# Three stage orders for each engine in the attention phase, and two tiles of the squared adjacency formed inside the GRU

## The chip, the cores and the metric

The kernel runs on one core of a Trainium2 chip. The metric is the device time of one execution in microseconds (us). A core has a matrix engine (TensorE, PE in the rows), a vector engine (VectorE, DVE), a scalar engine (ScalarE, ACT), GpSimd (POOL) and a queue engine for transfers (SyncE, SP). Each runs its own list of instructions in order; semaphores tie the lists together.

## The reference

The input is x with 16 graphs of 512 nodes and 128 features, and one sparse adjacency of 512x512 for all graphs. Four layers follow each other, each with a residual and a layer norm:

```python
x = _layernorm(x + gnn_0(x))   # five steps of a gated recurrent unit (GRU) over adj
x = _layernorm(x + gnn_1(x))   # attention over the neighbours, softmax, elu
x = _layernorm(x + gnn_2(x))   # Chebyshev: x, adj x, adj^2 x, adj^3 x times weights
x = _layernorm(x + gnn_3(x))   # pair scores, normalised over all pairs, leaky, softmax over columns
...
def step(h, _):
    m_in = jnp.einsum('nm,bmd->bnd', in_matrix, h)
    ...
    z = jax.nn.sigmoid(av @ w3_w.T + w3_b + u3)
    r = jax.nn.sigmoid(av @ w4_w.T + w4_b + u3)
    hv = jnp.tanh(av @ w5_w.T + w5_b + (r * h @ u5_w.T + u5_b))
    h = (1.0 - z) * h + z * hv
```

## The kernel before, in words

The work has two phases. Every operation is on tiles of 128 partitions, and a graph is 4 such tiles (NT = 4).

**The GRU.** Four graphs (slots s = 0 to 3) go together through five steps, and four groups of four graphs follow each other: 80 slots in all. `slots` writes for each engine one list of stages with a lead, so that in slot s the message product of slot s+3 (`messages`), the gate sums of s+2 (`z_sum`, `candidate_part`, `r_sum`), the candidate sum of s+1 and the turn of the new state of s (`to_natural`) stand together. In the last step of the last group, stages that would belong to a slot past the end are left out, so less and less work is left for the matrix engine: `to_natural` waits for the state that the vector engine updates.

**The attention phase.** From about 549 us on each graph b goes through some 60 stages: `x1_turn`, `project`, `near_row` (the matrix engine), `scores`, `shifts` (vector), `line_exps` (ScalarE, two exponentials for each of 4 rows), `probabilities` (vector), `prob_turns`, `prob_turn_2`, `prob_turn_3`, `attend` (matrix), `scaled_rows`, `elu_*`, a norm (moments on the vector engine, a power on POOL, `normalise` on the vector engine), `x2_high` and `x2_low` (the split of x2 in two parts on ScalarE and POOL), `x2_turn`, `once` (adjacency times x2), `weigh`, `twice` (squared adjacency times the result), a norm, `pair_terms`, `pair_means`, `pair_spread`, `pair_sums`, `pair_variance`, `column_terms`, `normed`, `edge_scores`, `leaky`, `edge_exp`, `shares`, `gather`, `sigmoid`, `sigmoid_residual` and the last norm. `ticks` gives every engine one list of (stage, lag); in tick t the stage works on graph t - lag, if there is one. A list is the same in all ticks, so in ticks 0 to 3 and after tick 15 it holds gaps where stages have no graph. Nothing but these lists and the semaphores decides when a stage runs. `last_group` brings the first norm of graphs 13 to 15 into ticks 0 to 2.

**The squared adjacency.** `adj_square` forms its 4 tiles of 128x512, four float32 matmuls each, over the two PSUM banks C0 and C1: tiles 0 and 1 in tick 1, tiles 2 and 3 in tick 2. `adj2_rows` copies them to SBUF, and `twice(0)` in tick 4 is the first to read them.

The lines that the rows name: L328 is four transposes (`to_natural`, `x1_turn`, `x2_turn`), L368 to L370 and L313 to L315 the gate and candidate sums, L320 to L323 `once` and `messages`, L433 `adj_square`, L451 `near_row`, L460 `project`, L465 the turns of probabilities, L489 `attend`, L515 and L517 `weigh`, L529 `twice`, L539 `pair_means`, L553 `pair_sums`, L560 `gather`; on the vector engine L971 `scores`, L981 to L986 `shifts`, L825 to L840 moments, L865 `normalise`, L1032 `pair_spread`, L1042 `pair_variance`. A float32 matmul shows as two records.

Of the kernel before, what the change touches and what calls it, by code (L numbers as in the profile page):

```python
# [6 lines left out]

# [10 lines left out]
P = 128  # L18
# [34 lines left out]
def build(nc, x_nat, x_tr, adj_nat, adj_tr, keep_pack, temp_pack, out):  # L53
    _, B, NT, D = x_nat.shape
# [6 lines left out]
    with ExitStack() as ctx:  # L61
# [193 lines left out]
        def ticks(eng, order):  # L255

            def tick(t, odd):
                for stage, lag, *args in order:  # L260
                    b = t - lag
                    if 0 <= b < B:
                        turn[0] = (odd + lag) % 2
                        stage(b, *args)
            deepest = max(lag for stage, lag, *args in order)
            for t in range(B + deepest):
                tick(t, t % 2)
# [40 lines left out]
        def _(pe):  # L308
# [105 lines left out]
            def to_natural(slot):  # L414
                wait(pe, h_ready, slot.q + 1)
                wait(pe, hN_lo_ready, S + slot.q - 1)
                if not (slot.final and slot.s >= 2):
                    wait(pe, hN_hi_ready, S + slot.q - 1)
                transposes(ps_t[slot.i], hT[slot.s]).then_inc(h_turned, 1)

            slots(pe, ((messages, 3), (to_natural, 0), (z_sum, 2), (candidate_sum, 1), (candidate_part, 2),
                       (state_part, 3), (r_sum, 2)))

            def adj_square(b):

                for j in (2 * b, 2 * b + 1) if isinstance(b, int) and b < 2 else ():
                    if j == 0:
                        pe.wait_ge(adjN_loaded, 16)
                        pe.wait_ge(hN_lo_ready, SLOTS + S)
                    if j >= 2:  # L430
                        pe.wait_ge(adj2_copied, j - 1)
                    for q in range(NT):
                        last = mm((C0, C1)[j % 2][:, :], edge[:, q, j * P:(j + 1) * P], adjT[:, q, :],  # L433
                                  start=(q == 0), stop=(q == NT - 1))
                    last.then_inc(adj2_ready, 1)
# [120 lines left out]
            def gather(b):  # L556
                wait(pe, shares_ready, b + 1)
                for i in range(NT):
# [5 lines left out]
            ticks(pe, ((twice, 4), (prob_turn_3, 2), (project, 1), (attend, 2, 0), (near_row, 1),  # L564
                   (gather, 5), (once, 3), (pair_means, 4), (x2_turn, 3), (attend, 2, 1),
                   (pair_sums, 4), (pair_row, 4), (attend, 2, 2), (attend, 2, 3),
                   (adj_square, 1), (x1_turn, 0), (weigh, 3), (prob_turns, 1), (prob_turn_2, 1)))
# [3 lines left out]
        def _(act):  # L571
# [54 lines left out]

            def adj2_rows(b):
                for j in (2 * b, 2 * b + 1) if isinstance(b, int) and b < 2 else ():
                    act.wait_ge(adj2_ready, j + 1)
                    copy(adj2T[:, j, :], (C0, C1)[j % 2][:, :]).then_inc(adj2_copied, 1)  # L630
# [88 lines left out]
            def sigmoid(b):  # L719
# [4 lines left out]
            ticks(act, ((line_exps, 1, 1), (u_cols, 3), (x2_cols, 3), (line_exps, 1, 2), (line_exps, 1, 3),  # L724
                   (normed, 4, 0), (normed, 4, 1), (elu_exp, 2), (normed, 4, 2), (x1_cols, 0),
                   (normed, 4, 3), (g_rows, 3), (prob_cols, 1, 0), (prob_cols, 1, 1),
                   (prob_cols, 1, 2), (edge_exp, 4, 0), (edge_exp, 4, 1), (edge_exp, 4, 2),
                   (edge_exp, 4, 3), (prob_cols, 1, 3), (projected, 0), (shares, 4),
                   (x2_high, 2), (normalise, 5, 3), (adj2_rows, 1), (sigmoid, 4),
                   (line_exps, 0, 0)))  # L730


        @block.vector
        def _(dve):
# [353 lines left out]
            def sigmoid_residual(b):  # L1088
# [4 lines left out]
            ticks(dve, ((last_group, 1, 1), (pair_terms, 4, 0), (pair_terms, 4, 1), (probabilities, 1, 0),  # L1093
                   (last_group, 1, 2), (sigmoid_residual, 5), (pair_spread, 4),
                   (probabilities, 1, 1), (pair_variance, 4), (moments_of, 5, 3),
# [80 lines left out]
```

## Time and profile before

| what | value |
| --- | --- |
| time, median of 3 runs | 973.37 us (971.96 to 973.77) |
| time of the profiled execution | 972.01 us |
| its span, first to last instruction | 970.2 us |
| mean granted clock of the matrix engine | 0.979 of full |
| busy: PE, PE weight loads, DVE, ACT, POOL | 94%, 81%, 86%, 69%, 10% |
| last turn of the GRU starts | 549.10 us |
| first scores of graphs 0, 4, 15 start | 555.76, 628.89, 877.43 us |

Times in the profile count from the first instruction. A group's columns are the start (or the busy time), the duration, the engine, the line, the operation, what it writes and reads, and in brackets how long the engine had been idle before it and what ended that. An idle engine costs nothing by itself; it costs when the one that waits is on the way to the end.

### The profile page before, as it was taken

Reading aid. Unit: us, or ns where it says so; the run is one execution under the profiler, and the core shown is the slowest. Engines: PE = TensorE matmul, PEld = TensorE weight load, DVE = VectorE, ACT = ScalarE, POOL = GpSimd, SP = SyncE. Lnnn points to the kernel's source line nnn. Section 1 sums busy time; section 2 is a strip of 40 time slices with the busy share of each in tenths; the row PEclk is TensorE's granted clock in tenths of the full one; section 3 lists DMA queues with packets and bytes.
Section 4 is the critical chain, followed back from the end, with each engine's and each line's share of the span. In section 5 each row is a group of like instructions: output and inputs, shape, how many; then the busy total and the mean of one; then the engine's idle time right before and its main releaser. Section 6 shows DMA issues by size and latency. Waiting matters only on the chain.

```text
span 970.2 us, 16288 instructions
## 1 busy us (share of the span) xinstructions
PE 916.7 (94%) x5230; PEld 789.5 (81%) x5230; DVE 837.5 (86%) x2525; ACT 672.3 (69%) x1241; POOL 95.5 (10%) x100
## 2 busy tenths in 40 slices
PE   8999999999999999999999698899999999999872
PEld 6888888888888888888888458899999999998862
DVE  6888888888888888888888675999999999999873
ACT  5666666666666666666666275788888888888654
POOL 0000000000000000000000001222222222222310
PEclk9999999999999999999999699999999999999996
DMA  9000000000010000000000000000000000000000
GB/s 343 10 0 1 0 22 22 1 0 0 0 44 0 0 0 0 22 22 1 0 0 0 1 0 1 1 2 23 12 12 13 13 12 12 12 12 12 12 23 22
DMA packets 6823, 16.55 MB, mean 17 GB/s; under 512 B 752, under 2 KB 752, under 8 KB 6256
## 3 DMA queue, kind: packets, MB, share of 16 engines
q1 hardware_dynamic: 6768, 15.87, 4.5%
q8 instruction: 28, 0.46, 0.2%
q14 instruction: 27, 0.22, 0.1%
HBM read 11.67 MB, written 4.19 MB: 16 GB/s over the span
## 4 chain that ended last, share of the span: by engine, by line
PE 60%; DVE 30%; issue 5%; ACT 3%; DMA 1%; POOL 0%; POOLq 0%; SPq 0%; ACTq 0%; DVEq 0%
PE bank L323 8%; PE bank L320 8%; PE bank L321 8%; PE bank L368 6%; PE bank L370 6%; PE bank L369 6%; PE bank L328 4%; PE bank L313 4%; PE bank L315 4%; PE bank L314 4%; DVE edge L1081 3%; DVE stats L825 3%; DVE state L992 3%; DVE state L971 3%; DVE edge L1066 3%
## 5 line engine op out<-in xcount | busy, mean ns | idle before, releaser
L320 PE MATMUL bank<-adjT_hi,hN 128*128 128x512 f32 x380 | 150.9, 397 | 4.7 <-issue 4.7
L321 PE MATMUL bank<-adjT_lo,hN 128*128 128x512 f32 x380 | 149.7, 394 | 0.0
L1112 POOL TENSOR_TENSOR rstd<-var_eps,minus_half 128x4 f32<-128x4 f32 x64 | 66.0, 1032 | 756.9 <-DVE var_eps L840 735.7
L602 ACT ACTIVATE work<-bank,bias_r 128x512 f32<-128x512 f32 x80 | 55.2, 690 | 108.4 <-PE bank L370 108.4
L323 PE MATMUL bank<-adjT_hi,hN 128*128 128x512 f32 x380 | 102.5, 392 | 0.0
L320 PEld LDWEIGHTS bank<-adjT_hi,hN 128*128 128x128 f32 x380 | 72.2, 190 | 19.7 <-issue 5.1
L323 PEld LDWEIGHTS bank<-adjT_hi,hN 128*128 128x128 f32 x380 | 72.0, 190 | 15.4
L321 PEld LDWEIGHTS bank<-adjT_lo,hN 128*128 128x128 f32 x380 | 72.2, 190 | 14.7
L573 ACT ACTIVATE mT_hi<-bank 128x512 fp32r<-128x512 f32 x80 | 47.9, 599 | 51.2 <-PE bank L323 51.2
L560 PE MATMUL bank<-yN,edge 128*128 128x128 f32 x512 | 63.5, 284 | 20.5 <-ACT yN L716 20.4
L560 PEld LDWEIGHTS bank<-yN,edge 128*128 128x128 f32 x512 | 60.4, 197 | 24.2 <-ACT yN L716 24.2
L939 DVE TENSOR_TENSOR work<-work,state 128x512 f32<-128x512 f32 x80 | 55.4, 692 | 27.8 <-ACT work L611 27.8
L368 PE MATMUL bank<-mT_hi,w_hi 128*128 128x512 f32 x160 | 69.6, 435 | 0.0
L740 DVE TENSOR_TENSOR hN<-bank,hN 128x512 fp32r<-128x512 f32 x64 | 44.3, 692 | 27.7 <-ACT hN L573 27.7
L489 PE MATMUL bank<-gatN,work 128*128 128x128 f32 x512 | 65.5, 277 | 0.8 <-ACT work L573 0.8
L573 ACT ACTIVATE parts<-work 128x512 fp32r<-128x512 f32 x80 | 50.7, 633 | 20.0 <-DVE work L930 20.0
L370 PE MATMUL bank<-mT_lo,w_hi 128*128 128x512 f32 x160 | 63.1, 394 | 0.0
L369 PE MATMUL bank<-mT_hi,w_lo 128*128 128x512 f32 x160 | 62.9, 393 | 0.0
L740 DVE TENSOR_TENSOR parts<-work,parts 128x512 fp32r<-128x512 f32 x80 | 55.4, 692 | 8.6 <-ACT parts L573 0.9
L529 PE MATMUL bank<-gN,adj2T 128*128 128x128 f32 x512 | 60.0, 275 | 2.5 <-ACT gN L573 2.5
L489 PEld LDWEIGHTS bank<-gatN,work 128*128 128x128 f32 x512 | 60.7, 192 | 1.1 <-ACT work L573 1.1
L529 PEld LDWEIGHTS bank<-gN,adj2T 128*128 128x128 f32 x512 | 58.4, 192 | 3.3 <-ACT gN L573 3.3
(171 smaller groups left out, 2330.6 us busy)
## 6 DMA issues: line engine op xcount, KB each, us to landing
state<-x_tr SPq DMA_DIRECT2D x16, 256.0 KB, 2.7
out<-x_all SPq DMA_DIRECT2D x16, 256.0 KB, 2.0
x_all<-x_nat SPq DMA_DIRECT2D x3, 1024.0 KB, 13.6
x_all<-x_nat SPq DMA_DIRECT2D x4, 256.0 KB, 7.1
adjT<-adj_tr SPq DMA_DIRECT2D x4, 256.0 KB, 6.0
edge<-adj_nat SPq DMA_DIRECT2D x1, 1024.0 KB, 9.7
work<-temp_pack SPq DMA_DIRECT2D x1, 512.0 KB, 7.3
work<-temp_pack SPq DMA_DIRECT2D x1, 384.0 KB, 6.9
```

Source lines behind the costliest of these rows:

```text
L320: mm(psum, xN_hi[:, j, :], aT_hi[:, j, :], start=(j == 0), stop=False)
L321: mm(psum, xN_hi[:, j, :], aT_lo[:, j, :], start=False, stop=False)
L323: last = mm(psum, xN_lo[:, j, :], aT_hi[:, j, :], start=False, stop=(j == NT - 1))
L368: mm(psum, wt_hi, mv_hi, start=start, stop=False, skip_group_check=True)
L369: mm(psum, wt_lo, mv_hi, start=False, stop=False, skip_group_check=True)
L370: return mm(psum, wt_hi, mv_lo, start=False, stop=stop, skip_group_check=True)
L489: last = mm(A0[:, i * D:(i + 1) * D], probT[:, j, i * P:(i + 1) * P], of_graph(gatN)[:, j, 0:D], start=(j == 0), stop=(j == NT - 1))
L529: last = mm(psum, adj2T[:, j, t * P:(t + 1) * P], gN[:, j, :], start=False, stop=(j == NT - 1), skip_group_check=True)
L560: last = mm(C0[:, i * D:(i + 1) * D], edge[:, j, i * P:(i + 1) * P], yN[:, j, :], start=(j == 0), stop=(j == NT - 1))
L573: return nc.scalar.activation(dst, src, ACT.Copy)
L740: return tt(dst, whole, hi.bitcast(F32), ALU.subtract)
L1112: nc.gpsimd.tensor_tensor(rstd[i][:, :], var_eps[i][:, :], minus_half[:, :], ALU.pow).then_inc(rstd_ready[i], 1)
```

## The change

`ticks` takes three lists for each engine, an opening one for ticks 0 to 3, the one of before for ticks 4 to 12 and a closing one from tick 13 on. A stage keeps count of the graphs that it has begun. If its lag falls from one list to the next, it makes up for the missed graphs in one tick; if it rises, it skips a tick. So each stage still sees every graph once, in order.

Tiles 0 and 1 of the squared adjacency move into the last step of the last group of the GRU, in pieces of 2, 2, 3 and 1 matmuls behind the other work of slots 0 to 3, into the banks A0 and A1 (the GRU's message banks). ScalarE copies both before its first tick. Tiles 2 and 3 stay in C0 and C1, now behind `near_row(0)`. `project` waits for two copies, since it writes A1, and `x1_turn` for the projection of the graph before.

```diff
+        STEADY, CLOSING = 4, 13
+        def ticks(eng, opening, steady, closing):
+            begun = collections.Counter()
+            for t in range(B + 9):
+                order = opening if t < STEADY else steady if t < CLOSING else closing
                 for stage, lag, *args in order:
-                    b = t - lag
-                    if 0 <= b < B:
-                        turn[0] = (odd + lag) % 2
+                    while begun[stage, *args] <= min(t - lag, B - 1):
+                        b = begun[stage, *args]
+                        begun[stage, *args] += 1
+                        turn[0] = b % 2
                         stage(b, *args)
...
+            def square_tile(j, psum, parts_of):
+                for q in parts_of:
+                    last = mm(psum[:, :], edge[:, q, j * P:(j + 1) * P], adjT[:, q, :],
+                              start=(q == 0), stop=(q == NT - 1))
+                if q == NT - 1:
+                    last.then_inc(adj2_ready, 1)
+
+            def early_square(slot):
+                if not slot.final:
+                    return
+                if slot.s == 0:
+                    pe.wait_ge(adjN_loaded, 16)
+                    pe.wait_ge(m_lo_ready, SLOTS - 1)
+                    square_tile(0, A0, range(0, 2))
+                if slot.s == 1:
+                    square_tile(0, A0, range(2, NT))
+                if slot.s == 2:
+                    pe.wait_ge(m_lo_ready, SLOTS)
+                    square_tile(1, A1, range(0, 3))
+                if slot.s == 3:
+                    square_tile(1, A1, range(3, NT))
...
-                       (state_part, 3), (r_sum, 2)))
+                       (state_part, 3), (r_sum, 2), (early_square, 0)))
             def adj_square(b):
...
+                for j in (2, 3) if b == 0 else ():
+                    if j == 2:
                         pe.wait_ge(hN_lo_ready, SLOTS + S)
...
+                    square_tile(j, (C0, C1)[j % 2], range(NT))
...
             def x1_turn(b):
                 wait(pe, x1_done, b + 2)
                 wait(pe, u_copied, b - 2)
+                wait(pe, projection_copied, b)
...
             def project(b):
...
+                wait(pe, adj2_copied, 2)
...
+            ticks(pe, ((attend, 2, 3), (pair_means, 4), (weigh, 3), (pair_row, 6), (x1_turn, 0),
...
+                  ((attend, 4, 2), (x1_turn, 2), (attend, 4, 3), (weigh, 5), (prob_turns, 3),
...
+            for j in range(2):
+                square_rows(j, (A0, A1)[j])
```

The matrix engine, end of the last GRU step and tick 0 before: the turn of slot 2's state, the candidate sum of slot 3, the turn of slot 3, then `x1_turn`, `project` and `near_row` of graph 0, and two tiles of squares.

```order
L328 MATMUL bank<-keep,state 128x128 x4
L313 MATMUL bank<-parts,u_hi 128x512
L314 MATMUL bank<-parts,u_lo 128x512
L315 MATMUL bank<-parts,u_hi 128x512
L328 MATMUL bank<-keep,state 128x128 x4
L328 MATMUL bank<-keep,x_all 128x128 x4
L460 MATMUL bank<-w_ext,x1T 128x130 x4
L451 MATMUL bank<-keep,gatN 128x128 x4
L433 MATMUL bank<-adjT,edge 128x512 x8
```

The same place after the change (line numbers are the changed kernel's, L330 for L328, L425 for L433, L480 for L460, L470 for L451).

```order
L425 MATMUL bank<-adjT,edge 128x512 x2
L330 MATMUL bank<-keep,state 128x128 x4
L315 MATMUL bank<-parts,u_hi 128x512
L316 MATMUL bank<-parts,u_lo 128x512
L317 MATMUL bank<-parts,u_hi 128x512
L425 MATMUL bank<-adjT,edge 128x512 x3
L330 MATMUL bank<-keep,state 128x128 x4
L425 MATMUL bank<-adjT,edge 128x512
L330 MATMUL bank<-keep,x_all 128x128 x4
L480 MATMUL bank<-w_ext,x1T 128x130 x4
L470 MATMUL bank<-keep,gatN 128x128 x4
L425 MATMUL bank<-adjT,edge 128x512 x8
```

Pieces of 2 (one more stands ahead of these rows), 3 and 1 matmuls are new; the last stands between the last turn and `x1_turn(0)`. The 8 behind `near_row` are tiles 2 and 3.

The matrix engine, from the last attends of tick 2 to `once(0)` before.

```order
L489 MATMUL bank<-gatN,work 128x128 x12
L433 MATMUL bank<-adjT,edge 128x512 x8
L328 MATMUL bank<-keep,x_all 128x128 x4
L465 MATMUL bank<-keep,state 128x128 x16
L460 MATMUL bank<-w_ext,x1T 128x130 x4
L489 MATMUL bank<-gatN,work 128x128 x4
L451 MATMUL bank<-keep,gatN 128x128 x4
L320 MATMUL bank<-adjT_hi,hN 128x512
```

The same place after (L509 is `attend`, L485 the turns, L322 `once`).

```order
L509 MATMUL bank<-gatN,work 128x128 x12
L330 MATMUL bank<-keep,x_all 128x128 x4
L485 MATMUL bank<-keep,state 128x128 x16
L480 MATMUL bank<-w_ext,x1T 128x130 x4
L509 MATMUL bank<-gatN,work 128x128 x4
L470 MATMUL bank<-keep,gatN 128x128 x4
L509 MATMUL bank<-gatN,work 128x128 x4
L330 MATMUL bank<-keep,x2N 128x128 x4
L322 MATMUL bank<-adjT_hi,hN 128x512
```

Two tiles of squares are gone ahead of `x1_turn(2)`, and one `attend` and `x2_turn(0)` have moved ahead of `once(0)`.

The vector engine, last graph, `pair_spread` to `column_terms` before.

```order
L1091 TENSOR_TENSOR x4pre<-sgN,work 128x512
L1032 TENSOR_REDUCE pq_mean<-bank 128x2
L1034 TENSOR_TENSOR pq_dev<-pq_cols,pq_mean 128x8
L1037 SCALAR_TENSOR_TENSOR pq_dev,pq_squares<-pq_dev 128x8
L1042 TENSOR_SCALAR e_var<-bank 128x1
L825 BN_STATS stats<-x4pre 128x6 x4
L833 BN_AGGR moments<-stats 128x2 x4
L840 TENSOR_SCALAR var_eps<-moments 128x4
L1059 TENSOR_SCALAR c_norm<-pq_dev,pq_mean,e_rstd 128x4
```

The same place after (48 is to be added to each line number).

```order
L1080 TENSOR_REDUCE pq_mean<-bank 128x2
L1082 TENSOR_TENSOR pq_dev<-pq_cols,pq_mean 128x8
L1085 SCALAR_TENSOR_TENSOR pq_dev,pq_squares<-pq_dev 128x8
L1090 TENSOR_SCALAR e_var<-bank 128x1
L1139 TENSOR_TENSOR x4pre<-sgN,work 128x512
L1107 TENSOR_SCALAR c_norm<-pq_dev,pq_mean,e_rstd 128x4
L1109 TENSOR_SCALAR c_one<-c_norm 128x4
L873 BN_STATS stats<-x4pre 128x6 x4
```

The residual behind the sigmoid now stands behind the variance, and the moments behind the column terms.

## Rows read from the trace of the kernel before

**Rows 1.** The page, part 1: busy us, share of the span, instructions.

```profile
PE 916.7 (94%) x5230; PEld 789.5 (81%) x5230; DVE 837.5 (86%) x2525; ACT 672.3 (69%) x1241; POOL 95.5 (10%) x100
```

**Rows 2.** Timeline of DVE, first instruction of scores: graphs 0 to 4 and 15.

```profile
555.76 0.69 DVE L971 CUSTOM_DVE_ANT_0 state<-bank,mask 128x512 f32<-128x512 f32 x1 [3.42 <-PE bank L451]
...
569.97 0.69 DVE L971 CUSTOM_DVE_ANT_0 state<-bank,mask 128x512 f32<-128x512 f32 x1 [2.41 <-PE bank L451]
...
585.25 0.68 DVE L971 CUSTOM_DVE_ANT_0 state<-bank,mask 128x512 f32<-128x512 f32 x1
...
606.68 0.69 DVE L971 CUSTOM_DVE_ANT_0 state<-bank,mask 128x512 f32<-128x512 f32 x1 [0.17 <-PE bank L451]
...
628.89 0.69 DVE L971 CUSTOM_DVE_ANT_0 state<-bank,mask 128x512 f32<-128x512 f32 x1
...
877.43 0.69 DVE L971 CUSTOM_DVE_ANT_0 state<-bank,mask 128x512 f32<-128x512 f32 x1
```

**Rows 3.** Timeline of PE, last GRU step and first chain.

```profile
530.74 0.48 PE L368 MATMUL bank<-mT_hi,w_hi 128*128 128x512 f32 x1
...
532.91 0.39 PE L368 MATMUL bank<-parts,u_hi 128*128 128x512 f32 x1
...
536.54 0.75 PE L328 MATMUL bank<-keep,state 128*128 128x128 f32 x4 [2.11 <-DVE state L947]
536.95 0.77 PE L368 MATMUL bank<-mT_hi,w_hi 128*128 128x512 f32 x1
...
540.69 0.40 PE L368 MATMUL bank<-mT_hi,w_hi 128*128 128x512 f32 x1
...
545.51 0.63 PE L315 MATMUL bank<-parts,u_hi 128*128 128x512 f32 x1
...
549.10 1.11 PE L328 MATMUL bank<-keep,state 128*128 128x128 f32 x4 [2.96 <-DVE state L947]
...
551.75 2.10 PE L460 MATMUL bank<-w_ext,x1T 128*128 128x130 f32 x8 [0.69 <-ACT x1T L573]
```

**Rows 4.** Timeline of PE, ticks 1 to 3.

```profile
564.99 1.53 PE L465 MATMUL bank<-keep,state 128*128 128x128 f32 x12 [1.04 <-DVE state L992]
...
572.45 7.03 PE L433 MATMUL bank<-adjT,edge 128*128 128x512 f32 x16
...
582.17 1.13 PE L460 MATMUL bank<-w_ext,x1T 128*128 128x130 f32 x8
...
584.06 0.65 PE L451 MATMUL bank<-keep,gatN 128*128 128x128 f32 x4
587.45 0.47 PE L320 MATMUL bank<-adjT_hi,hN 128*128 128x512 f32 x1 [2.74 <-issue]
...
591.85 0.60 PE L328 MATMUL bank<-keep,x2N 128*128 128x128 f32 x4
592.29 2.84 PE L489 MATMUL bank<-gatN,work 128*128 128x128 f32 x24
```

**Rows 5.** Timeline of all engines, end of tick 3.

```profile
600.17 3.74 PE L529 MATMUL bank<-gN,adj2T 128*128 128x128 f32 x32
...
603.94 0.89 DVE L825 BATCH_NORM_STATS2 stats<-bank 128x6 f32<-128x128 f32 x4 [4.48 <-PE bank L529]
...
606.02 0.62 PE L451 MATMUL bank<-keep,gatN 128*128 128x128 f32 x4
...
611.08 0.15 DVE L986 SCALAR_TENSOR_TENSOR bias_s<-gatN,shift 128x4 f32<-128x4 f32 x1
```

**Rows 6.** Timeline of all engines, closing ticks.

```profile
905.70 0.17 DVE L1032 TENSOR_REDUCE pq_mean<-bank 128x2 f32<-128x8 f32 x1 [1.35 <-PE bank L539]
...
907.20 0.16 DVE L1042 TENSOR_SCALAR e_var<-bank 128x1 f32<-128x1 f32 x1 [0.93 <-PE bank L553]
...
955.83 5.92 PE L560 MATMUL bank<-yN,edge 128*128 128x128 f32 x32 [10.76 <-ACT yN L716]
```

More of the change, by code:

```diff
@@ L8 @@
+import collections
 from contextlib import ExitStack
@@ L562, in gather @@
                 last.then_inc(gathered_ready, 1)
-            ticks(pe, ((twice, 4), (prob_turn_3, 2), (project, 1), (attend, 2, 0), (near_row, 1),
+            ticks(pe, ((attend, 2, 3), (pair_means, 4), (weigh, 3), (pair_row, 6), (x1_turn, 0),
+                   (pair_sums, 6), (prob_turns, 1), (twice, 3), (prob_turn_2, 1),
+                   (prob_turn_3, 1), (project, 0), (attend, 1, 0), (near_row, 0), (attend, 1, 1),
+                   (x2_turn, 2), (once, 2), (attend, 1, 2), (adj_square, -1), (gather, 5)),
+                  ((twice, 4), (prob_turn_3, 2), (project, 1), (attend, 2, 0), (near_row, 1),
                    (gather, 5), (once, 3), (pair_means, 4), (x2_turn, 3), (attend, 2, 1),
                    (pair_sums, 4), (pair_row, 4), (attend, 2, 2), (attend, 2, 3),
-                   (adj_square, 1), (x1_turn, 0), (weigh, 3), (prob_turns, 1), (prob_turn_2, 1)))
+                   (adj_square, 1), (x1_turn, 0), (weigh, 3), (prob_turns, 1), (prob_turn_2, 1)),
+                  ((attend, 4, 2), (x1_turn, 2), (attend, 4, 3), (weigh, 5), (prob_turns, 3),
+                   (prob_turn_2, 3), (twice, 5), (prob_turn_3, 3), (project, 2), (attend, 3, 0),
+                   (adj_square, 0), (near_row, 2), (gather, 6), (once, 4), (pair_means, 5),
+                   (pair_row, 5), (x2_turn, 4), (pair_sums, 5), (attend, 3, 1)))
         @block.scalar
@@ L625, in _, with square_rows @@
                         (z_tanh, 2), (candidate_tanh, 1)))
+            def square_rows(j, psum):
+                act.wait_ge(adj2_ready, j + 1)
+                copy(adj2T[:, j, :], psum[:, :]).then_inc(adj2_copied, 1)
             def adj2_rows(b):
-                for j in (2 * b, 2 * b + 1) if isinstance(b, int) and b < 2 else ():
-                    act.wait_ge(adj2_ready, j + 1)
-                    copy(adj2T[:, j, :], (C0, C1)[j % 2][:, :]).then_inc(adj2_copied, 1)
+                for j in (2, 3) if b == 0 else ():
+                    square_rows(j, (C0, C1)[j % 2])
+            for j in range(2):
+                square_rows(j, (A0, A1)[j])
             def normalise(b, i):
@@ L1126, in _ @@
                 root(b, 0)
-            ticks(pool, ((root, 4, 2), (x2_low, 3), (pair_root, 4), (root, 5, 3), (root, 2, 1)))
+            ticks(pool, ((root, 5, 3), (pair_root, 6), (x2_low, 3), (root, 2, 1), (root, 3, 2)),
+                  ((root, 4, 2), (x2_low, 3), (pair_root, 4), (root, 5, 3), (root, 2, 1)),
+                  ((root, 3, 1), (root, 4, 2), (x2_low, 3), (pair_root, 4), (root, 5, 3)))
 def kernel(x, adj, L0_gnn_w3_w, L0_gnn_w3_b, L0_gnn_u3_w, L0_gnn_u3_b, L0_gnn_w4_w, L0_gnn_w4_b, L0_gnn_w5_w,
```

88 lines of the change are left out of this document (56 added, 32 removed).

## The prediction

> **What bounds the kernel now.** I read the page first. Over the whole span the matrix engine is busy 94% and the vector engine 86% [rows 1], so neither share alone says which one a change would shorten. The timeline of the vector engine says more. `scores` is the stage that opens a tick's last quarter, and its first instruction dates the ticks [rows 2]: graph 0 at 555.76, graph 1 at 569.97, graph 2 at 585.25, graph 3 at 606.68, graph 4 at 628.89, and graph 15 at 877.43. From graph 4 to graph 15 there are 11 ticks in 877.43 - 628.89 = 248.54 us, 22.59 us each, and in them the vector engine has no gap worth a name. There an order can only lose. The reader is to see where it does have gaps: 3.42 us before graph 0's scores, 2.41 before graph 1's, 4.48 before the third norm's statistics in tick 3 [rows 2, 5], and 1.35 and 0.93 in the closing [rows 6]. The change touches just these stretches, so I walk the opening chain from stage to stage, with the durations and the time from producer to consumer of rows 2 to 5, and ask of each wait which event ends it in the new order.
>
> **Term 1, the squares in the last GRU step and the first chain.** The squared adjacency has 4 tiles of 4 float32 matmuls, each shown as two records; 16 records, two tiles, took 7.03 us at the full clock [rows 4], so 0.88 us for one matmul. Tiles 0 and 1 now stand in the last step as 2, 2, 3 and 1 matmuls: 1.76, 1.76, 2.64 and 0.88 us. The first three stand ahead of a wait for a finished state: before the turn of slot 1 the matrix engine idles 2.11 us, before that of slot 3 2.96 us [rows 3], before slot 2's about as long. So three of the four are covered. The fourth stands between the last turn and `x1_turn(0)`, which starts the first chain, and costs 0.88.
>
> They also do something that the diff doesn't say. After the 2.11 us of idleness the matmuls of the z sum to the second candidate part (9 of them) run at the half clock, 1.2 GHz: 540.69 - 536.95 = 3.74 us against 532.91 - 530.74 = 2.17 us for the same nine one slot earlier, at 2.4 GHz [rows 3]. With 1.76 us of squares in it the gap is 0.3 us. I take it that the clock stays up: 1.57 us less on the matrix engine, 1.4 at slot 2's update, and 0.7 more at slot 3's, whose three candidate matmuls, which ended at 546.14, ran at half too. The last turn then starts at 549.10 - 2.1 = 547.0. From there at the full clock: a turn 0.60 for 1.11, and `project` 1.13 for 2.10 [rows 3, 4]. Before it took 6.66 us from 549.10 to the first scores at 555.76; I take 6.66 + 0.88 - 0.97 (`project`) - 3 times 0.46 (the turn, `x1_turn` and `near_row`, four transposes each) = 5.2, so scores(0) at 552.2. The norm of graph 13 now stands ahead of scores(0), and its reciprocal root comes at about 551.0, so it ends at 552.05: just hidden. ScalarE copies the two tiles between its last GRU stage and `x1_cols(0)`, where it was idle. **Gain 3.5.** Bounds: 4.0 with no cost of the fourth piece, and a loss of 3.9 if the clock is low (second part of the rivals).
>
> **Term 2, ticks 1 and 2.** Tick 1 keeps its limits: two tiles (now 2 and 3) still fill the matrix engine for 7.0 us behind `near_row(0)`, and the four probabilities come when ScalarE has run eight exponentials, as before. The time from scores(0) to scores(1), 14.21 us, stays. In tick 2 two tiles are gone from between `attend` and `x1_turn(2)`. Their 7.03 us [rows 4] cost nothing before: the matrix engine was waiting for graph 1's probabilities anyway. What they did was to keep it busy. Now it ends `x1_turn(2)` about 3.5 us after near_row(1) and waits some 6.2 us. After 2.74 us of idleness its matmuls ran at half: once(0) took 591.85 - 587.45 = 4.40 us [rows 4] where the full clock would give some 2.85 (twelve matmuls at the 0.24 of rows 3, where nine take 2.17), 1.55 more. A wait of 1.04 us left the clock up [rows 4]. So I charge the same 1.55 us to the chain from `prob_turns(1)` to `near_row(2)` (bounds: 0, and 4.2 if all its 4.9 us of turns, projection and attends double). On the other side moments and norm no longer set scores(2): the scaling and both ELU stages stand between the probabilities, and the vector engine is done 1.1 us before near_row(2). The probabilities end at scores(1) + 9.55, near_row(2) is ready 4.95 + 1.55 later and scores(2) starts 0.25 behind that, at +16.3, where it was 585.25 - 569.97 = 15.28. **Loss 1.0**, from 3.7 to a gain of 0.5.
>
> The Trainium skill, TensorE: Matmul & The Clock Gate, section HAM oscillation, has it that a kernel whose stages are shorter than the waits between them starts every stage at the half rate. By that rule rival 5 below would hold, and the sum would be 2.7 us where the row gives 5.4. This case's trace agrees with the page in that the half rate follows the 2.74 us of idleness at 587.45.
>
> **Term 3, tick 3.** Here most of the gain arises. Before, near_row(2) to near_row(3) took 606.02 - 584.06 = 21.96 us, in which the matrix engine idled 2.74 (once(0) stood in the next tick's list, behind nothing, and waited for the split of x2) and lost 1.55 to the clock. In the new order attend(1) and `x2_turn` stand before once(0) and fill that wait, so the same work takes 17.7. `twice(0)` moves ahead of the third probability turn. Counted from near_row(2): x2_turn 0.44, once 2.85, then what stood between the first attend and twice(0), 600.17 - 592.29 = 7.88, less one turn of 0.44, then twice 3.6 and 0.3 to the vector engine [rows 4, 5]: the third norm's statistics, whose wait was 4.48 us [rows 5], start at scores(2) + 14.5. Statistics and moments 1.4, norm 1.1 and norm 1.4 follow, scores at + 18.5, and the last instruction of the shifts starts at + 22.0. Before it was 611.08 - 585.25 = 25.8 [rows 2, 5]. **Gain 3.8**, bounds 2.5 and 4.6.
>
> **Term 4, tick 4.** From that instruction to scores(4) it was 628.89 - 611.08 = 17.8 us before. Now `pair_means` can't be hidden behind prior work, the matrix engine waits 0.9 in it; against this nothing is left of tick 3's backlog. I reach 18.0. **Loss 0.2**, give or take 0.6.
>
> **Term 5, steady and closing.** Ticks 5 to 12 have the order of before. In the closing order the full ticks (14 to 17) put sigmoid_residual behind pair_variance, and `x2_turn` and `pair_row` before `pair_sums`. What covered pq_mean's and e_var's arrival is gone: some 0.1 and 0.25 us a tick, 1.4 in four ticks at most; I take 0.7. In the light ticks the wait for pair_means (1.35, [rows 6]) is set by once, as before, and column_terms coming ahead of moments_of gains what the moments then take: nothing. The last gather, 5.92 us at half clock [rows 6], stays. **Loss 0.7**, from 2 to a gain of 1.
>
> **Sum.** 3.5 - 1.0 + 3.8 - 0.2 - 0.7 = 5.4 us. The profiled execution took 972.0 with a span of 970.2; I expect a span of 964.8 and a time of 966.6. The median of before is 973.4, 1.4 above its profiled execution, so the forecast is 973.4 - 5.4 = 968.0.
>
> **Rivals.**
> 1. *The clock falls nowhere new* in tick 2: term 2 is a gain of 0.5, the sum 6.9, the time 966.5. For it speaks that part of the half stretch may pass while the engine still idles; against, that the wait is over twice the one at 587.45.
> 2. *The squares run at half clock* and block the GRU's tail. Before, the candidate sum of slot 3 ran at half and ended at 546.1. Three matmuls at the half price (1.7 each, twice 0.88) would end at 551.2, where the last turn wants to start at 549.1: 2.1 late, and the fourth costs 1.75, with nothing gained. Term 1 becomes a loss of 3.9, the sum -2.0, the time 975.4: slower. It decides from the point where the clock at the second or third piece is half. Against it speaks that the first piece starts 0.23 us behind a row of matmuls at full clock, and that the gaps left (0.3, 0.5, 0.6) are below the 1.04 that left the clock up. The same page, section on a second failure mode, says that frequent short idle times between groups of matmuls can make the clock go up and down; this would be that case, and the trace of before doesn't show it.
> 3. *The opening gain is eaten*: tick 3 is bound by the vector engine or by ScalarE's exponentials, near_row(3) is early for nothing, term 3 only 1.5. The sum is 3.1, and with term 5 at its bound of 2 it is 1.8: the time 971.6, inside 0.2%.
> 4. *The closing order costs more*: x2_high now stands behind the four scaled copies of `normalise` on ScalarE, and once waits for what follows it. In a full tick I find the split of x2 ready hardly before once wants it; if each of six ticks loses 0.9, the sum is 5.4 + 0.7 - 5.4 = 0.7 and the time 972.7.
> 5. *Tick 2's whole chain runs at half*: 4.2 us for 1.55, the sum 2.7, the time 970.7. For it speaks the long wait, against it that once(0)'s own half stretch ended before once(0) did.
>
> **How the numbers follow.** My forecast and its neighbourhood 0.45, rival 1 0.20, rival 2 0.10, rival 3 0.08, rival 4 0.07, rival 5 0.10. A difference under 0.2% (1.9 us) can't be told from none here. The forecast has gains from 1.5 to 7, rival 1 from 5.5 to 8.5, rival 5 from 1.5 to 4: faster 0.43 + 0.20 + 0.09, and 0.01 of rival 4. Slower are rival 2 and 0.01 of rival 4, together 0.11, and the rest, 0.16, is the same. The range 964.8 to 973.0 leaves out rival 2 and the lower edge of rival 1, and takes in the rest.
>
> **What would show it.** Right: PE's records from 537 to 556 at 0.39 us (128x512, split) and 0.275 us (128x130), the first scores near 552.3, the second 14.2 later, the third 16.5 later with transposes at half speed before it, once(0) without idleness ahead of it, the fourth scores 18.5 after the third, and a wait for L549 (twice) below 1 us. Wrong: a half clock at 544 to 551, a start of the last turn after 549, a tick above 22.7 us between graphs 12 and 15, or a gap before the mean of the pair terms longer than 1.4.

## The result, and the profile after

The changed kernel takes 966.73 us (median of 4 runs, 965.65 to 967.69), the kernel before took 973.39 beside it (971.96 to 973.77): the ratio is 0.9936, with a 95% interval of 0.9923 to 0.9948. The forecast was 968.0, range 964.8 to 973.0. The profiled execution has a span of 963.9 us for 970.2, 6.3 less, and a mean granted clock of 0.988 for 0.979.

The page after, part 1 (busy us, share, instructions), answers to [rows 1]:

```profile
PE 911.8 (95%) x5230; PEld 785.4 (81%) x5230; DVE 837.9 (87%) x2525; ACT 671.9 (70%) x1241; POOL 101.5 (11%) x100
```

No engine has less to do; the matrix engine's 4.9 us less are matmuls that run at the full clock. The first scores instruction of each graph dates the ticks again (timeline of the vector engine after, graphs 0 to 4 and 15; compare [rows 2]):

```profile
552.48 0.69 DVE L1019 CUSTOM_DVE_ANT_0 state<-bank,mask 128x512 f32<-128x512 f32 x1 [0.27 <-PE bank L470]
...
566.65 0.69 DVE L1019 CUSTOM_DVE_ANT_0 state<-bank,mask 128x512 f32<-128x512 f32 x1 [3.51 <-PE bank L470]
...
583.23 0.69 DVE L1019 CUSTOM_DVE_ANT_0 state<-bank,mask 128x512 f32<-128x512 f32 x1 [2.62 <-PE bank L470]
...
601.67 0.69 DVE L1019 CUSTOM_DVE_ANT_0 state<-bank,mask 128x512 f32<-128x512 f32 x1
...
622.24 0.69 DVE L1019 CUSTOM_DVE_ANT_0 state<-bank,mask 128x512 f32<-128x512 f32 x1
...
870.94 0.68 DVE L1019 CUSTOM_DVE_ANT_0 state<-bank,mask 128x512 f32<-128x512 f32 x1
```

Graph 0 is 3.28 us earlier. Then the distances are 14.17, 16.58, 18.44 and 20.57 us, for 14.21, 15.28, 21.43 and 22.21 before. From graph 4 to graph 15 it is 248.70 for 248.54, and from there to the end 92.96 for 92.77. So all that was gained is gained before 622 us.

The last GRU step (timeline of the matrix engine after; L425 is a piece of a square tile, L330 four transposes, L480 `project`; compare [rows 3]):

```profile
536.89 0.66 PE L330 MATMUL bank<-keep,state 128*128 128x128 f32 x4 [0.39 <-DVE state L995]
...
542.41 0.66 PE L330 MATMUL bank<-keep,state 128*128 128x128 f32 x4 [0.39 <-DVE state L995]
...
544.06 2.74 PE L425 MATMUL bank<-adjT,edge 128*128 128x512 f32 x6
...
547.18 0.66 PE L330 MATMUL bank<-keep,state 128*128 128x128 f32 x4 [0.38 <-DVE state L995]
...
549.87 1.16 PE L480 MATMUL bank<-w_ext,x1T 128*128 128x130 f32 x8 [0.74 <-ACT x1T L601]
...
551.79 0.65 PE L470 MATMUL bank<-keep,gatN 128*128 128x128 f32 x4 [0.76 <-ACT gatN L601]
```

The turns take 0.66 for 1.11 and `project` 1.16 for 2.10. What the clock did shows in a view of two stretches, after and then before (stretch, length, busy times of PE, PE weight loads, DVE, ACT, POOL, then the granted clock as a share of 2.4 GHz, the DMA share and GB/s; the numbers of instructions are in brackets):

```profile
544.00:551.00 7.00, 5.88 (x25) 3.12 (x24) 4.92 (x17) 2.26 (x4) 0.95 (x1) 1.00 0.01 2
551.00:557.00 6.00, 5.25 (x17) 2.58 (x16) 5.47 (x25) 1.75 (x4) 0.05 (x1) 1.00 0.00 0
```

```profile
544.00:551.00 7.00, 4.04 (x15) 2.66 (x13) 4.92 (x11) 0.69 (x1) 0.00 (x0) 0.50 0.01 2
551.00:557.00 6.00, 4.56 (x15) 3.38 (x15) 2.51 (x14) 1.26 (x3) 1.01 (x1) 0.50 0.00 0
```

Tick 2 and the start of once(0) after (timeline of the matrix engine; L485 turns of probabilities, L322 once; compare [rows 4]):

```profile
576.29 3.77 PE L485 MATMUL bank<-keep,state 128*128 128x128 f32 x16 [6.55 <-DVE state L1040]
579.85 1.94 PE L480 MATMUL bank<-w_ext,x1T 128*128 128x130 f32 x8
...
584.46 0.47 PE L322 MATMUL bank<-adjT_hi,hN 128*128 128x512 f32 x1
```

After 6.55 us of idleness 16 transposes take 3.77 us and `project` 1.94 for 1.13. Here the change loses. once(0) follows its predecessor with no wait, where it had waited for 2.74 us.

The end of tick 3 and the light ticks of the closing (vector engine after, and the last gather; compare [rows 5, 6]):

```profile
597.66 0.89 DVE L873 BATCH_NORM_STATS2 stats<-bank 128x6 f32<-128x128 f32 x4 [1.43 <-PE bank L549]
...
604.91 0.16 DVE L1034 SCALAR_TENSOR_TENSOR bias_s<-gatN,shift 128x4 f32<-128x4 f32 x1
...
899.22 0.17 DVE L1080 TENSOR_REDUCE pq_mean<-bank 128x2 f32<-128x8 f32 x1 [1.76 <-PE bank L559]
...
900.27 0.16 DVE L1090 TENSOR_SCALAR e_var<-bank 128x1 f32<-128x1 f32 x1 [0.47 <-PE bank L573]
...
949.76 5.64 PE L580 MATMUL bank<-yN,edge 128*128 128x128 f32 x32 [11.39 <-ACT yN L750]
```

### The profile page after: what moved, and what is told of

It is laid out like the page before. It is cut to its first block, busy times and chain, and to the rows that moved or that the text cites. A ratio compares the mean times of both kernels' runs of the same rounds, so it can differ in the third digit from the quotient of the medians.

```text
span 963.9 us, 16291 instructions
## 1 busy us (share of the span) xinstructions
PE 911.8 (95%) x5230; PEld 785.4 (81%) x5230; DVE 837.9 (87%) x2525; ACT 671.9 (70%) x1241; POOL 101.5 (11%) x100
## 4 chain that ended last, share of the span: by engine, by line
PE 59%; DVE 31%; issue 5%; ACT 3%; DMA 1%; POOL 1%; SPq 0%; POOLq 0%; ACTq 0%; DVEq 0%
PE bank L325 8%; PE bank L322 8%; PE bank L323 8%; PE bank L370 6%; PE bank L372 6%; PE bank L371 6%; PE bank L330 4%; PE bank L315 4%; PE bank L317 4%; PE bank L316 4%; DVE stats L873 4%; DVE state L1040 3%; DVE edge L1129 3%; DVE state L1019 3%; DVE edge L1114 3%
## 5 line engine op out<-in xcount | busy, mean ns | idle before, releaser
L322 PE MATMUL bank<-adjT_hi,hN 128*128 128x512 f32 x380 | 149.4, 393 | 0.0
L1184 POOL TENSOR_TENSOR rstd<-var_eps,minus_half 128x4 f32<-128x4 f32 x64 | 69.3, 1084 | 745.6 <-DVE var_eps L888 729.2
L322 PEld LDWEIGHTS bank<-adjT_hi,hN 128*128 128x128 f32 x380 | 71.4, 188 | 14.7
L509 PE MATMUL bank<-gatN,work 128*128 128x128 f32 x512 | 65.9, 277 | 0.9 <-ACT work L601 0.9
L509 PEld LDWEIGHTS bank<-gatN,work 128*128 128x128 f32 x512 | 60.9, 192 | 1.5 <-ACT work L601 1.3
```

Source lines behind the costliest of these rows:

```text
L322: mm(psum, xN_hi[:, j, :], aT_hi[:, j, :], start=(j == 0), stop=False)
L509: last = mm(A0[:, i * D:(i + 1) * D], probT[:, j, i * P:(i + 1) * P], of_graph(gatN)[:, j, 0:D], start=(j == 0), stop=(j == NT - 1))
L1184: nc.gpsimd.tensor_tensor(rstd[i][:, :], var_eps[i][:, :], minus_half[:, :], ALU.pow).then_inc(rstd_ready[i], 1)
```

## The experiments

The changed kernel does four things at once: squares in the GRU, fewer of them in tick 2, an opening order, a closing order. Theory: the squares act as filling that keeps the clock up, the opening order fills waits, and tick 2 pays for the filling it lost. Rivals: the orders do it all; the clock is a bystander; the closing order costs. The table has each kernel's median with its ratio to the kernel before, and from its profiled execution the start of scores(0), the time from there to scores(15), and from there to the end.

| kernel | us | ratio, 95% interval | scores(0) | 0 to 15 | 15 to end |
| --- | --- | --- | --- | --- | --- |
| before | 973.39 | 1 | 555.76 | 321.67 | 92.77 |
| after | 966.73 | 0.9936 [0.9923, 0.9948] | 552.48 | 318.46 | 92.96 |
| 1 squares, steady order | 969.22 | 0.9970 [0.9958, 0.9983] | 551.96 | 320.21 | 93.6 |
| 2 no closing order | 966.33 | 0.9943 [0.9923, 0.9962] | 552.05 | 318.47 | 93.8 |
| 3 before + filling in the GRU | 969.47 | 0.9973 [0.9961, 0.9985] | 551.94 | 321.76 | 93.8 |
| 4 after + filling in tick 2 | 965.43 | 0.9937 [0.9918, 0.9957] | 551.80 | 316.69 | 94.6 |
| 5 orders, squares as before | 968.81 | 0.9951 [0.9937, 0.9966] | 556.46 | 316.71 | 94.6 |
| 6 = 4, other pieces | 966.52 | 0.9933 [0.9920, 0.9946] | 551.89 | 316.64 | 94.7 |
| 7 = 6 + filling in the closing | 964.18 | 0.9898 [0.9881, 0.9914] | 554.72 | 317.75 | 91.1 |
| 8 after + filling in the closing | 964.71 | 0.9916 [0.9903, 0.9929] | 552.04 | 318.51 | 91.1 |
| 9 before + filling at once | 971.32 | 0.9998 [0.9986, 1.0010] | 557.01 | 320.18 | 92.3 |
| 10 before + all fillings | 967.12 | 0.9947 [0.9929, 0.9965] | 553.73 | 320.15 | 91.6 |
| 11 = 7 + filling in the opening | 962.18 | 0.9897 [0.9878, 0.9916] | 552.06 | 317.66 | 91.1 |
| 12 = 11 + filling in tick 1 | 961.51 | 0.9889 [0.9870, 0.9907] | 551.88 | 316.56 | 91.1 |

Filling is float32 matmuls whose result nobody reads, of the adjacency everywhere but in the opening of kernel 11 (there six of 128x128 from a constant tile); nothing of the reference is left out in any of these kernels. The kernel before stood beside them at medians of 972.08 (1 to 4), 973.34 (5 to 8), 972.12 (9 to 11) and 972.85 us (12), so medians of different rows compare within about 1 us. The ratios are better for that; they are not exactly the quotients of these medians. Each kernel has one profiled execution. Between kernels that share the stage, ticks 2, 3 and 4 repeat within 0.2 us, while scores(0) and the closing differ by up to 2.8 and 1.7 us, with the clock.

### 1. The squares alone, and 2. no closing order

```diff
-                order = opening if t < STEADY else steady if t < CLOSING else closing
+                order = steady                                    # 1
+                order = opening if t < STEADY else steady         # 2
```

> The changed kernel with the old list in all ticks, so that of the change only the early tiles of the squared adjacency are left. If the early tiles act by keeping the matrix engine's clock up: last turn of the GRU near 547.2, scores(0) near 552.5, the half clock gone before 556. Tick 2 has lost its two tiles here too, so the matrix engine idles there and the turns run at half: scores(1) to scores(2) 16.5 to 17 where it was 15.3; tick 3 keeps its 25.8. In all 1.5 to 2.5 us faster than before (971 to 972). If the orders do nothing and the squares all: 966.7. If the early tiles only move work: no difference to before in scores(0).

> The changed kernel with the steady list in place of the closing one. If the closing order costs the uncovered waits of four full ticks and gives nothing back: 0.2 to 0.7 us faster than the changed kernel, a span of 963.2 to 963.7, scores(15) to the end 92.8 as in the kernel before. If the closing list is where a part of the gain arises: 1 to 3 us slower than the changed kernel (968 to 970).

The first missed in tick 3: with the old lists it took 18.75 us, not 21.4, so tick 3 is 2.7 us shorter without any new order, where the change has 3.0. But 1.2 of that is tick 2's loss given back (16.44 us for 15.28): over ticks 2 and 3 together kernel 1 takes 35.19 us, for 36.71 before and 35.02 after, a gain of 1.5. Tick 4 kept its 22.21. In 1 the wait before once(0) is shorter, and the clock stays up through it (granted 1.00 from 583 to 587 us; matrix engine, kernel 1):

```profile
583.66 0.47 PE L322 MATMUL bank<-adjT_hi,hN 128*128 128x512 f32 x1 [1.12 <-issue]
```

In kernel 2 the last four intervals between scores, graphs 11 to 15, take 22.66, 22.59, 22.58 and 22.57 us for 22.67, 22.66, 22.61 and 22.59, its longer end, 93.8 us, has one gather at half clock (5.47 us for 3.84), and the times can't be told apart: the closing order does nothing to the time that can be measured.

### 3. Useless matmuls in the GRU, and 4. in tick 2

```diff
# 3: kernel before, in the last GRU step, pieces of 2, 2, 3 and 1
...
+                for q in (range(0, 2), range(2, NT), range(0, 3), range(3, NT))[slot.s]:
+                    mm((A0, A1)[slot.s // 2][:, :], edge[:, q, 0:P], adjT[:, q, :], start=(q == 0), stop=(q == NT - 1))
# 4: changed kernel, opening list, in tick 2 behind x1_turn
+                   (filler, 2),      # six matmuls into C1
...
```

> The kernel before, with matmuls added whose results nothing reads, as many and at the same places in the last GRU step as the early tiles (2, 2, 3 and 1); all lists and all four tiles as before. Clock theory: work added makes it faster. Last turn near 547.2, scores(0) near 552.5 for 555.76, and 2.5 to 3.3 us less in all (970.1 to 970.9). Rival (what helps is that the work is gone from ticks 1 and 2, or that the orders changed): no gain, or a loss of the last piece's 0.9 to 1.7 us.

> The changed kernel with six float32 matmuls (12 records, 5.3 us) in tick 2 behind x1_turn(2), into a bank that is free there, read by nothing. They shorten the idle time of 6.55 us ahead of the probabilities' turns to some 1.3. Clock theory: no half clock from 574.7 to 581.5, turns x16 in 2.0 instead of 3.8 us, scores(1) to scores(2) 14.7 to 14.9 instead of 16.58, in all 1.7 us faster than the changed kernel (965.0). Rival (tick 2 is set by ScalarE and the vector engine): no difference, 966.7.

Kernel 3 only adds work, and is faster than the kernel before. Its last turn and `project` read like those of the changed kernel:

```profile
546.70 0.66 PE L328 MATMUL bank<-keep,state 128*128 128x128 f32 x4 [0.38 <-DVE state L958]
...
549.34 1.16 PE L471 MATMUL bank<-w_ext,x1T 128*128 128x130 f32 x8 [0.69 <-ACT x1T L584]
```

So the first gain is the clock's; that the matmuls were the squares is a by-product. In kernel 4 tick 2 takes 14.57 us for 16.58 (matrix engine, kernel 4, and further down its gather(13) and last gather):

```profile
575.62 1.53 PE L492 MATMUL bank<-keep,state 128*128 128x128 f32 x12 [1.40 <-DVE state L1047]
...
910.72 5.47 PE L587 MATMUL bank<-yN,edge 128*128 128x128 f32 x32 [2.10 <-ACT yN L757]
...
948.92 5.75 PE L587 MATMUL bank<-yN,edge 128*128 128x128 f32 x32 [11.38 <-ACT yN L757]
```

Yet the span is only 0.8 us shorter (963.1), since gather(13) now ran at half clock and the closing took 1.7 longer. Its ratio to the kernel before, 0.9937, is that of the changed kernel, 0.9936: the gain in tick 2 is shown by the stretch, not by the time. In the changed kernel the same gather, behind the same wait, ran at full:

```profile
913.16 3.84 PE L580 MATMUL bank<-yN,edge 128*128 128x128 f32 x32 [2.10 <-ACT yN L750]
```

This is not the doing of the filling in tick 2. In the nine kernels without filling ahead of it, gather(13) took 5.47 us in kernels 2 to 6 and 3.84 in the kernels before, after, 1 and 9, and kernels 2, 3 and 5 have no filling in tick 2. Behind the wait of 1.93 us of the steady order it was full in three and half in two, behind the 2.10 of the new one full in one and half in three.

### 5. The orders alone, 6. the fourth matmul moved

```diff
# 5: changed kernel; nothing in the GRU, squares in ticks 1 and 2 behind x1_turn
-                       (state_part, 3), (r_sum, 2), (early_square, 0)))
+                       (state_part, 3), (r_sum, 2)))
...
-                for j in (2, 3) if b == 0 else ():
+                for j in (2 * b, 2 * b + 1) if b < 2 else ():
...
-                   (x2_turn, 2), (once, 2), (attend, 1, 2), (adj_square, -1), (gather, 5)),
+                   (x2_turn, 2), (once, 2), (attend, 1, 2), (gather, 5)),     # (adj_square, 1) behind x1_turn
# 6: kernel 4, with pieces of 2, 2, 4 and 0
-                    square_tile(1, A1, range(0, 3))
-                if slot.s == 3:
-                    square_tile(1, A1, range(3, NT))
+                    square_tile(1, A1, range(NT))
```

> The changed kernel's three lists, with the four square tiles formed where they were before: tiles 0 and 1 in tick 1 and 2 and 3 in tick 2, behind the turn of x1; nothing is added to the GRU. If tick 3's gain came with the squares (the old lists kept it, at 18.75 us), tick 3 is back near 21.4 us and tick 4 keeps its 20.6, so that the orders are worth about 1.6 to 1.9 us. If the lists alone give tick 3 as well, it takes 18.4 to 18.8 us, and the orders are worth 4.5 us. Both expect the clock to fall again in the last GRU step, scores(0) at 555.8 us, and ticks 1 and 2 at 14.2 and 14.6 to 15.3 us. In all 968.9 by the second, 971.5 by the first, beside 973.4.

> The kernel with six useless matmuls in tick 2, and besides all four matmuls of tile 1 in slot 2's piece, none in slot 3's (pieces of 2, 2, 4 and 0). If the matmul of slot 3's piece lies in the way of the last message chain, this brings up to 0.9 us, at the cost of slot 2's chain; if the last state is bound elsewhere it changes nothing. I expect scores(0) at 551.4 (551.8 with the piece of one), and 965.0 in all beside 965.4; by the other view 965.4 or more.

Kernel 5 gives tick 3 as well: 14.72, 18.52 and 20.57 us for ticks 2 to 4. Over ticks 2 and 3 together that is 33.24 us, as in kernel 4 (14.57 and 18.67). So the orders alone gain 3.5 us there (36.71 - 33.24), the squares' move alone 1.5 (kernel 1), and both together only 1.7. The full clock of once(0) comes with either; what the orders add to it, the half clock of tick 2 takes back. Its stretch from scores(0) to scores(15) is 1.75 us shorter than the changed kernel's, because two tiles still stand in tick 2 and keep the clock up. Moving two tiles into the GRU buys 3.3 us before scores(0) and gives 1.8 of it back in ticks 2 and 3 (35.02 - 33.24). The time of 968.81 is that of the second theory.

Kernel 6 has no gain: the last turn starts at 547.01 for 546.51, since the fourth matmul is now ahead of it, and scores(0) at 551.89 for 551.80. The wait before the first turns of probabilities in tick 1 grew from 1.97 to 2.51 us, and the clock stayed up behind it (matrix engine, kernel 6):

```profile
561.12 1.53 PE L490 MATMUL bank<-keep,state 128*128 128x128 f32 x12 [2.51 <-DVE state L1045]
```

### 7, 8. Filling in the closing

```diff
             def gather(b):
+                if isinstance(b, int) and b >= B - 3:
+                    for q in range(12 if b == B - 1 else 2):
+                        mm(A2[:, :], adjT[:, q % NT, 0:P], adjT[:, q % NT, :], start=True, stop=True)
                 wait(pe, shares_ready, b + 1)
```

> The kernel before this one, and besides useless fp32 matmuls of adjT in front of the last three gathers: 2 before gather(13) and gather(14), where TensorE stands for 2.10 and 1.72 us, and 12 before gather(15), where it stands for 11.4 us. If the clock falls for want of work, it stays up: gather(15) takes 3.84 us for 5.64 to 5.75, gather(13) 3.84 for the 5.47 it took in the last execution, and the time from scores(15) to the end is 91.1 us for 92.96 (94.64 with the drop at gather(13)). In all 963.2 to 963.5. If the useless matmuls are only in the way, the time is 0.1 to 1 us above that of the kernel without them.

> The changed kernel, with those useless matmuls before the last three gathers and nothing else. By the clock theory 1.9 us less from scores(15) to the end (91.1 for 92.96) and 964.8 for 966.7 in all, tick 2 unchanged with its half clock (16.6 us). If they are in the way, 966.8 to 967.7.

Matrix engine, kernel 8:

```profile
937.82 10.55 PE L579 MATMUL bank<-adjT 128*128 128x512 f32 x24
949.34 3.84 PE L583 MATMUL bank<-yN,edge 128*128 128x128 f32 x32 [0.98 <-ACT yN L753]
```

The last gather takes 3.84 us for 5.64, and the closing 91.1 in both. Kernel 7's profiled execution lost 2.8 us ahead of scores(0) and 1.1 in tick 1: the granted clock fell at the start of the GRU (0.50 from 13 to 17 us) and in tick 1. The two kernels' intervals overlap. The fall at the start, and the changed kernel at the same place, which stayed at full behind a longer wait (matrix engine, kernel 7 and then the changed kernel):

```profile
12.76 0.76 PE L370 MATMUL bank<-parts,u_hi 128*128 128x512 f32 x1 [1.89 <-DVE parts L796]
```

```profile
13.14 0.47 PE L370 MATMUL bank<-parts,u_hi 128*128 128x512 f32 x1 [2.34 <-DVE parts L788]
```

### 9, 10. The old orders with filling

```diff
             def once(b):
-                wait(pe, x2_hi_ready, b + 1)
-                wait(pe, x2_lo_ready, b + 1)
                 wait(pe, u_copied, b)
                 wait(pe, projection_copied, min(b + 3, B) if isinstance(b, int) else b + 3)
+                if isinstance(b, int) and b < 2:
+                    for q in range(3 - b):
+                        mm(B1[:, :], adjT[:, q, 0:P], adjT[:, q, :], start=True, stop=True)
+                wait(pe, x2_hi_ready, b + 1)
+                wait(pe, x2_lo_ready, b + 1)
```

> The kernel before, with useless fp32 matmuls of adjT into B1 while TensorE waits for x2 in front of once(0) and once(1) (3 and 2 of them, 2.6 and 1.8 us, where it stood for 2.74 and 1.98 us). Nothing is computed otherwise, no order is changed, and the squares stay in ticks 1 and 2. If tick 3's 21.4 us came from once(0) at half clock (4.4 us for 2.9, u late, and ScalarE's exponentials queued behind its copy), it takes 18.6 to 18.9 us now; tick 4 has once(1) at full, 21.0 to 22.2. In all 969.8 to 970.6 beside 973.4. If it came from the order or from the squares' place, tick 3 stays at 21.4 to 22.1 us and the whole at 973.4 or up to 0.7 above.

> The kernel before with all fillers and no edit of the change: useless matmuls in the last GRU step, before once(0) and once(1), and before the last three gathers. If the change's gain is the clock's but for the orders' 1.6 us in tick 4, the gains add up: 3.9 (last GRU step), 2.7 (tick 3), 1.9 (closing), so 964.9 beside 973.4, and tick 4 stays near 22. If they don't add, since a clock kept up in one place falls in another, 966 to 970.

Kernel 9 lies between the theories: tick 3 is 19.95 us, 1.48 less than before, where 18.6 to 18.9 was expected, and the time, 971.32 for an expected 969.8 to 970.6, is the same as before within its interval (its profiled scores(0) was 1.25 us late, ahead of all that was changed). Its once(0) runs at full clock (matrix engine, kernel 9):

```profile
585.81 2.74 PE L506 MATMUL bank<-adjT 128*128 128x512 f32 x6
588.78 0.48 PE L320 MATMUL bank<-adjT_hi,hN 128*128 128x512 f32 x1 [0.23 <-POOL hN L1125]
```

It starts 2.25 us after scores(2) (588.78 - 586.53), as before (587.45 - 585.25 = 2.20); in kernel 1 it starts 1.08 after (583.66 - 582.58). That is the other 1.1 us, and it is no gain of its own. The norm that once(0) waits for (vector engine, the kernel before, kernel 1 and kernel 9):

```profile
584.22 1.12 DVE L865 TENSOR_SCALAR x2N<-x2pre,moments,rstd 128x128 f32<-128x128 f32 x4 [1.12 <-POOL rstd L1112]
```

```profile
580.39 1.12 DVE L913 TENSOR_SCALAR x2N<-x2pre,moments,rstd 128x128 f32<-128x128 f32 x4 [1.13 <-POOL rstd L1184]
```

```profile
585.50 1.12 DVE L868 TENSOR_SCALAR x2N<-x2pre,moments,rstd 128x128 f32<-128x128 f32 x4 [1.13 <-POOL rstd L1115]
```

From scores(0) to this norm it is 28.46 us before and 28.43 in kernel 1: the half clock of tick 2 delays `near_row`, for which scores(2) waits 1.07 us there, and not the norm. From the norm to scores(3) it is 22.46 us before, 20.94 in kernel 1 and 20.98 in kernel 9. With the old lists, tick 2's loss therefore costs nothing in the end, and the clock of once(0) is the whole gain, 1.5 us. Tick 4 stays at 22.22 though once(1) now runs at full: the clock was no part of its gain.

Kernel 10 reaches 0.9947 with none of the change's edits; its interval overlaps the changed kernel's. It misses the 964.9 of the sum of its parts: tick 3 gave 1.5 of 2.7, and the profiled scores(0) came 1.8 later than kernel 3's, with the clock at half from 12.6 to 16.0 us.

### 11, 12. Filling in the opening too

```diff
# 11: kernel 7, state_part, ahead of the first wait
+                    for _ in range(6):
+                        mm(bank[7][:, 0:P], mean_of[:, :], mean_of[:, :], start=True, stop=True)
# 12: kernel 11, prob_turns, ahead of its wait
+                if isinstance(b, int) and b == 0:
+                    for q in range(2):
+                        mm(A0[:, :], adjT[:, q, 0:P], adjT[:, q, :], start=True, stop=True)
```

> The changed kernel with the fillers of tick 2 and of the closing, and besides six useless 128x128 matmuls where TensorE first waits for the split state (idle 1.89 us, after which it ran at half clock from 11.7 to 18.6 us in one execution and not in others). If the clock theory holds there too, the runs no longer spread from 961.3 to 965.4: all lie at 961.3 to 963. If not, they spread as before, around 964.2.

> The kernel before this one, and two useless fp32 matmuls into A0 in tick 1, in front of the first turns of probabilities, where TensorE stood for 2.50 us and then ran at half clock (3.34 us for 16 transposes, tick 1 15.30 for 14.17 us). By the clock theory tick 1 is back at 14.2 us and the whole at 961.0 beside 962.2. If the clock falls in another place instead, 962.2 as before.

Kernel 11's runs lie from 961.2 to 962.8, where kernel 7's lay from 961.3 to 965.4, as the clock theory expects; with five runs each and ratios of 0.9897 and 0.9898 this is a hint and no proof. Its tick 1 fell to half, in kernel 12 it did not (first turns of probabilities, matrix engine, kernel 11 and then kernel 12):

```profile
561.28 3.34 PE L492 MATMUL bank<-keep,state 128*128 128x128 f32 x16 [2.50 <-DVE state L1050]
```

```profile
558.43 1.88 PE L499 MATMUL bank<-adjT 128*128 128x512 f32 x4
561.11 1.53 PE L492 MATMUL bank<-keep,state 128*128 128x128 f32 x12 [0.79 <-DVE state L1053]
```

That the filling did it is likely, but kernel 6, without filling in tick 1, stayed at full behind the same wait of 2.51 us. Kernel 12 has the lowest median: 961.51 us, runs from 961.3 to 962.2, mean clock 0.998, 1.1% under the kernel before and 0.5% under the changed kernel's median. Its interval is apart from the changed kernel's and overlaps those of 7 and 11.

## Why the prediction was right, and where it missed

The terms, forecast and measured by the same points of the two profiles: term 1 gain 3.5, measured 3.28; term 2 loss 1.0, measured 1.26; term 3 gain 3.8, measured 25.83 - 21.68 = 4.15; term 4 loss 0.2, measured gain 0.48; term 5 loss 0.7, measured 0.35 (0.16 up to graph 15, 0.19 behind it). The sum was 5.4 and came out at 6.3. Terms 1 and 2 came out 0.2 and 0.3 us worse than said, terms 3, 4 and 5 0.35, 0.7 and 0.35 better. That the time of 966.73 lies nearer to rival 1's 966.5 than to the forecast of 968.0 is chance, as rival 1's condition, a full clock in tick 2, did not hold. Nor does the range from 964.8 leave out rival 1's lower edge, as was said: its 8.5 us of gain would be 964.9.

**Term 1** held in its mechanism and size: the last turn at 547.18 where 547.0 was forecast, in an execution that was 0.3 late before the step began, scores(0) at 552.48 for 552.2, the norm of graph 13 just hidden (0.27 idle before scores(0)). Kernel 3 shows that the clock is the cause. Rival 2 is out: no piece ran at half. The Trainium skill, TensorE: Matmul & The Clock Gate, section on a second failure mode, has frequent short idle times between groups of matmuls sending the clock up and down; this trace doesn't show that, the granted clock is 1.00 from 541 to 557 us across waits of 0.39, 0.22, 0.38 and 0.74.

**Term 2** had the right wait (6.55 us for 6.2) and the right effect, and its half clock mis-sized: the charge of 1.55, borrowed from once(0), came out at 2.0 (16.58 against 14.57 in kernel 4), because all sixteen transposes and the whole of `project` lay in the half stretch. The gain set against it was 0.7 for 0.55. Rivals 1 and 5 (nothing, and all 4.9 us doubled) are both out. The row at 576.29 starts at half behind 6.55 us of idleness. The Trainium skill, TensorE: Matmul & The Clock Gate, section on HAM oscillation, has this of a kernel whose stages are shorter than their waits for transfers and start at the half rate every time; here the wait is for the vector engine.

**Term 3** gave the right number for half a reason. It said that the new order fills once(0)'s wait and so saves its idleness and its clock, which is true of the changed kernel (no wait at 584.46). It did not see that with the tiles out of tick 2 the old lists keep once(0)'s clock too (kernel 1), nor that the order's part of the gain hangs on the clock in tick 2: over ticks 2 and 3 the orders alone are worth 3.5 us, but on top of the squares' move only 0.2 (35.19 - 35.02). Also its twice wait was to be below 1 us, and is 1.43.

**Term 4 is the step that failed**, by its sign: a gain of 0.48 outside its 0.2 loss, give or take 0.6. The matrix engine does wait, 0.35 us before the mean of the pair terms (606.81) and 0.72 before the sum of their squares (607.92), but this is not on the way to scores(4): the vector engine has other work meanwhile and its rows show no more than two idle times, 0.31 and 0.67 us, from scores(3) to scores(4). Counted by scores, tick 4 gained 1.64 us, all of it from the opening order (22.21 in kernel 1, 20.57 in kernels 2 and 5); 1.16 of that was booked in term 3, as the norm that stood behind scores(3) now stands ahead of it.

**Term 5** was half as large as said, and kernel 2 can't tell it from nothing. The waits it spoke of did move: before the mean of the pair terms 1.76 us for 1.35, over the 1.4 named as a sign of error, and 0.47 for 0.93 behind it. They about cancel.

Rival 3 is out by term 3, rival 4 by the ticks of the closing, none over 22.67.

What stays open: what decides whether a given wait of about 2 us lets the clock fall, and so the spread of 2 us between executions of one kernel. It can't be told from the wait's length alone. Nor did these runs single out the fillings at the start of the GRU and in tick 1, where the clock fell in some executions and not in others.

## What to carry to other kernels

Before moving work out of an idle stretch because it "costs nothing there", read what the clock does next: it may be the work that keeps the matrix engine at full rate for the chain behind it. Test a clock theory by adding useless matmuls, a cheap experiment, and if they help, keep them or put real work there. And when two edits come together, try each alone, and count over a stretch whose ends neither edit moves: in tick 3 by itself each of the two seemed to buy the same, 2.7 and 2.9 us, while over ticks 2 and 3 the orders alone bought 3.5, the squares' move 1.5 and both 1.7.

## What was unexpected of the hardware

Useless work shortened the stretch behind it in four places of the profiled executions: in the last GRU step (kernel 3), in tick 2 (kernel 4), at once(0) (kernel 9) and at the last gather (kernel 8). At the start of the GRU the granted clock fell in kernels 5, 7, 9 and 10, before the turns of tick 1 in kernels 7 and 11; with filling there it stayed at full, but so it did in the other kernels without. In the last GRU step alone filling made the kernel before 0.27% faster, and kernel 12 is 0.5% faster than the changed kernel.

Waits of the same length were followed by either clock. Before gather(13), 1.93 us left 3.84 us for its matmuls in the kernel before and 5.47 in kernel 3, and 2.10 us left 3.84 in the changed kernel and 5.47 in kernel 4. In tick 1, 2.51 us left the clock at full in kernel 6 and 2.50 did not in kernel 7. At the start of the GRU 2.34 us left it at full (changed kernel) where 1.89 did not (kernel 7). So a gain of 2 us in one place can be hidden by chance in another: kernel 4 won 2.0 us in tick 2 and lost 1.7 in the closing of its profiled execution.
